# Block diagonals of keys and attention weights written by DMAs, with units passing in four steps

## The edit

Keys are now written once, as a plain tile `kt` of 128 x 512, and four DMAs on SyncE's queue copy its four bands of 32 partitions to the diagonal blocks of `k_diag`, 2 KB to a partition. The weights of both layers are transposed whole into `turned`, and four DMAs likewise fill `at_diag`. The columns of both diagonals are laid out block by block for that, and the matmuls read them with strides. Softmax works in place (`shifted`, `normed` and `weighted` go), and layer 2 has two value tiles. Attention to a unit now comes one step after its scores, so that a unit passes in four steps (layer 1 enters and scores in i, attends in i+1; layer 2 scores in i+2, attends in i+3), and the stages of a step are put in another order on every engine.

```diff
+            def spread_keys(n, u):                       # SyncE
+                sp.wait_ge(k_kept[n], u + 1)
+                wait(sp, scores_out[n], u)
+                for h in range(HEADS):
+                    r = slice(h * ATT, (h + 1) * ATT)
+                    sp.dma_start(in_blocks(k_diag[n])[r, h, :], kt[n][r, :]).then_inc(k_spread[n], DMA)
+            def spread_probs(n, u):
+                sp.wait_ge(turned_ready[n], u + 1)
+                wait(sp, o_out[n], u)
+                for j in range(GROUP):
+                    r = slice(j * FIELDS, (j + 1) * FIELDS)
+                    sp.dma_start(in_blocks(at_diag[n])[r, j, :], turned[n][r, :]).then_inc(at_spread[n], DMA)
+            def step(i):
+                if 0 <= i - 1 < UNITS:
+                    spread_probs(0, i - 1)
+                if i % 2 == 0 and RINGS <= i // 2 + 2 < BLOCKS:
+                    continuous(i // 2 + 2)
+                if i < UNITS:
+                    spread_keys(0, i)
+                if 0 <= i - 2 < UNITS:
+                    spread_probs(1, i - 2)
+                if 0 <= i - 1 < UNITS:
+                    spread_keys(1, i - 1)
...
             def scores(n, u):                            # TensorE
                 wait(pe, q_ready[n], u + 1)
-                wait(pe, k_ready[n], u + 1)
+                pe.wait_ge(k_spread[n], (u + 1) * SPREAD)
...
+                keys = k_diag[n][:, :].rearrange("p (h s k) -> p h s k", h=HEADS, k=FIELDS)
-                                            qt[n][:, s * FIELDS:(s + 1) * FIELDS], k_diag[n][:, s * HD:(s + 1) * HD],
+                                            qt[n][:, s * FIELDS:(s + 1) * FIELDS], keys[:, :, s, :],
...
             def attend(n, u):
-                wait(pe, at_ready[n], u + 1)
+                pe.wait_ge(at_spread[n], (u + 1) * SPREAD)
+                weights = at_diag[n][:, :].rearrange("p (j b q) -> p j b q", j=GROUP, q=FIELDS)
...
             def keys(n, u):                              # ScalarE
                 wait(act, k_out[n], u + 1)
-                for h in range(HEADS):
-                    r = slice(h * ATT, (h + 1) * ATT)
-                    to = k_diag[n][r, :].rearrange("p (s h k) -> p s h k", h=HEADS, k=FIELDS)[:, :, h]
-                    last = nc.scalar.activation(to, by_key(ps_k)[r], ACT.Identity,
-                                                bias=bias[r, 4 * n + 1:4 * n + 2])
-                last.then_inc(k_ready[n], 1)
+                wait(act, k_spread[n], u * SPREAD)
+                nc.scalar.activation(kt[n][:, :], ps_k[:, :], ACT.Identity,
+                                     bias=bias[:, 4 * n + 1:4 * n + 2]).then_inc(k_kept[n], 1)
-            def spread(u):
-                wait(act, turned_ready, u + 1)
-                wait(act, o_out[1], u)
-                for j in range(GROUP):
-                    r = slice(j * FIELDS, (j + 1) * FIELDS)
-                    to = at_diag[1][r, :].rearrange("p (b j q) -> p b j q", j=GROUP, q=FIELDS)[:, :, j]
-                    last = nc.scalar.activation(to, by_key(turned)[r], ACT.Copy)
-                last.then_inc(at_ready[1], 1)
...
-                wait(dve, o_out[n], u)                   # VectorE, in normalise of layer 1
-                for j in range(GROUP):
-                    r = slice(j * FIELDS, (j + 1) * FIELDS)
-                    to = at_diag[n][r, :].rearrange("p (b j q) -> p b j q", j=GROUP, q=FIELDS)[:, :, j]
-                    last = nc.vector.transpose(to, by_key(normed[n])[r])
-                last.then_inc(at_ready[n], 1)
+            def turn(n, u):
+                wait(dve, norm_done[n], u + 1)
+                wait(dve, at_spread[n], u * SPREAD)
+                nc.vector.transpose(turned[n][:, :], probs[n][:, :]).then_inc(turned_ready[n], 1)
```

More of the change, by code:

```diff
@@ L115 @@
 for _i in range(-1, UNITS):
-    FOLDS_BY[_i] = _folded + len(FOLDS_AT.get(_i, [])[0:1])
     _folded += len(FOLDS_AT.get(_i, []))
+    FOLDS_BY[_i] = _folded
 GATHER_COL = []
@@ L192, in build @@
         qt = [sb(f"qt{n}", [P, COLS]) for n in range(2)]
+        kt = [sb(f"kt{n}", [P, COLS]) for n in range(2)]
         k_diag = [sb(f"k_diag{n}", [P, HEADS * COLS]) for n in range(2)]
-        v = [sb(f"v{n}", [P, COLS]) for n in range(2)]
+        v = [[sb(f"v{n}{b}", [P, COLS]) for b in range(n + 1)] for n in range(2)]
         row_max = [sb(f"row_max{n}", [P, UNIT]) for n in range(2)]
@@ L198, in build @@
         row_inv = [sb(f"row_inv{n}", [P, UNIT]) for n in range(2)]
-        shifted = [sb(f"shifted{n}", [P, COLS]) for n in range(2)]
         probs = [sb(f"probs{n}", [P, COLS]) for n in range(2)]
-        normed = [sb(f"normed{n}", [P, COLS]) for n in range(2)]
-        turned = sb("turned", [P, COLS])
+        turned = [sb(f"turned{n}", [P, COLS]) for n in range(2)]
         at_diag = [sb(f"at_diag{n}", [P, GROUP * COLS]) for n in range(2)]
         z = sb("z", [P, COLS])
-        weighted = sb("weighted", [P, COLS])
         logit_part = sb("logit_part", [P, SAMPLES])
@@ L242, in build @@
         q_ready = [sem(f"q_ready{n}") for n in range(2)]
-        k_ready = [sem(f"k_ready{n}") for n in range(2)]
+        k_kept = [sem(f"k_kept{n}") for n in range(2)]
+        k_spread = [sem(f"k_spread{n}") for n in range(2)]
         v_ready = [sem(f"v_ready{n}") for n in range(2)]
@@ L251, in build @@
         norm_done = [sem(f"norm_done{n}") for n in range(2)]
-        turned_ready = sem("turned_ready")
-        at_ready = [sem(f"at_ready{n}") for n in range(2)]
+        turned_ready = [sem(f"turned_ready{n}") for n in range(2)]
+        at_spread = [sem(f"at_spread{n}") for n in range(2)]
         o_out = [sem(f"o_out{n}") for n in range(2)]
@@ L264, in build, with in_blocks @@
         CONSTS = 12
+        SPREAD = GROUP * DMA
+        def in_blocks(t):
+            return t[:, :].rearrange("p (j c) -> p j c", j=GROUP)
         def by_key(t):
@@ L299, in _, with continuous @@
             sp.dma_start(logit_w[:, :], a["logit_w"]).then_inc(layer_loaded, DMA)
-            for b in range(BLOCKS):
+            def continuous(b):
                 wait(sp, ctns_done, 2 * (b - RINGS) + 2)
@@ L305, in _ @@
                              ).then_inc(ctns_loaded[b % RINGS], DMA)
+            def spread_keys(n, u):
[21 more added lines that the diff above has]
+                    spread_keys(1, i - 1)
+            for b in range(RINGS):
+                continuous(b)
+            sp.wait_ge(consts_ready, CONSTS)
+            for i in range(UNITS + 2):
+                step(i)
             for n, part in enumerate((EARLY, LATE)):
@@ L363, in fields_in @@
                 wait(pe, y1_ready, u)
-                wait(pe, fold_done, FOLDS_BY[u - 1])
+                pe.wait_ge(fold_done, FOLDS_BY[u - 1])
                 y = ps_y[0:EMB, 0:Y_COLS].rearrange("p (s f) -> p s f", f=LOOKED)
@@ L414, in scores @@
                 wait(pe, q_ready[n], u + 1)
-                wait(pe, k_ready[n], u + 1)
+                pe.wait_ge(k_spread[n], (u + 1) * SPREAD)
                 wait(pe, shift_done[n], u)
+                keys = k_diag[n][:, :].rearrange("p (h s k) -> p h s k", h=HEADS, k=FIELDS)
                 for s in range(UNIT):
                     g, j = divmod(s, GROUP)
-                    last = nc.tensor.matmul(ps_s[n][j * FIELDS:(j + 1) * FIELDS, g * HD:(g + 1) * HD],
-                                            qt[n][:, s * FIELDS:(s + 1) * FIELDS], k_diag[n][:, s * HD:(s + 1) * HD],
+                    to = ps_s[n][j * FIELDS:(j + 1) * FIELDS, g * HD:(g + 1) * HD]
+                    last = nc.tensor.matmul(to.rearrange("p (h k) -> p h k", h=HEADS),
+                                            qt[n][:, s * FIELDS:(s + 1) * FIELDS], keys[:, :, s, :],
                                             start=True, stop=True, tile_position=(0, j * FIELDS))
@@ L427, in attend @@
                 wait(pe, v_ready[n], u + 1)
-                wait(pe, at_ready[n], u + 1)
+                pe.wait_ge(at_spread[n], (u + 1) * SPREAD)
+                weights = at_diag[n][:, :].rearrange("p (j b q) -> p j b q", j=GROUP, q=FIELDS)
+                values = v[n][u % (n + 1)]
                 for g in range(GROUPS):
@@ L431, in attend @@
                         r = slice(h * ATT, (h + 1) * ATT)
[L432 to L435, removed]
+                        to = ps_o[n][r, g * GROUP_COLS:(g + 1) * GROUP_COLS]
+                        last = nc.tensor.matmul(to.rearrange("p (j q) -> p j q", j=GROUP),
+                                                values[:, g * HD + h * ATT:g * HD + (h + 1) * ATT],
+                                                weights[:, :, g * HEADS + h, :],
                                                 start=False, stop=g == GROUPS - 1, tile_position=(0, h * ATT))
@@ L450, in step @@
             def step(i):
[L451 to L454, removed]
                 pieces = PIECES_AT.get(i, [])
                 folds = FOLDS_AT.get(i, [])
[L457 to L468, removed]
```

(198 more changed lines are left out.)

## The computation

```python
onehot_fields = xx[onehot_i] * onehot_x[..., None]
mh_fields = (xx[mh_i] * mh_x[..., None]).sum(axis=2)
mh_fields = jnp.transpose(mh_fields, (1, 0, 2))
ctns_fields = ctns[..., None] * xy
y = jnp.concatenate([onehot_fields, mh_fields, ctns_fields], axis=1)
y = _attn_block(y, QW1, Qb1, KW1, Kb1, VW1, Vb1, RW1, Rb1)
y = _attn_block(y, QW2, Qb2, KW2, Kb2, VW2, Vb2, RW2, Rb2)
out = jax.nn.sigmoid(y.reshape(y.shape[0], -1) @ logitW.T + logitb)

def _attn_block(y, QW, Qb, KW, Kb, VW, Vb, RW, Rb):
    Q = (y @ QW.T + Qb).reshape(b, f, HEADS, ATT)        # K, V likewise
    Res = y @ RW.T + Rb
    A = softmax(einsum('bqhd,bkhd->bhqk', Q, K), axis=-1)
    O = einsum('bhqk,bkhd->bqhd', A, V).reshape(b, f, HD)
    return relu(O + Res)
```

## Where the time went without the edit

| What | Value |
|---|---|
| median of 3 runs | 1285.13 us |
| the profiled execution: its own time, and the span of its trace | 1285.72 us, 1283.9 us |
| busy over the span: TensorE matmul, VectorE, ScalarE, GpSimd | 1046.1, 993.3, 904.5, 717.4 us |
| stretch 60 to 1284 us (the 64 units): length, TensorE busy, VectorE busy, ScalarE busy | 1224.0, 1023.9, 960.2, 895.3 us |
| mean granted TensorE clock of the span, as a share of full | 0.945 |
| the chain of work that ended last, by engine | ScalarE 37%, TensorE 33%, VectorE 16%, issue 11% |
| softmax of one unit, means: max, subtract, exp, sum, reciprocal, multiply, whole transpose | 690, 692, 630, 679, 253, 697, 711 ns |
| TensorE for all units: weighted values (L433), scores (L419), values (L401) | 163.5, 139.5, 136.6 us |
| all DMA engines, mean busy share in the stretches between 60 and 1120 us | 0.18 to 0.21 |

### One profiled run, no edit

The page is one execution under the profiler, slowest core; times in us unless marked ns, Lnnn a source line. Parts: engine busy times, 40 slices in busy tenths (PEclk is TensorE's granted clock), DMA queues, the critical chain, the costliest instruction groups (busy, mean ns, idle before and its releaser), DMA issues.

```text
span 1283.9 us, 30628 instructions
## 1 busy us (share of the span) xinstructions
PE 1046.1 (81%) x12432; PEld 718.7 (56%) x12432; DVE 993.3 (77%) x1890; ACT 904.5 (70%) x1491; POOL 717.4 (56%) x739
## 2 busy tenths in 40 slices
PE   2568888888888888898788888889888888889886
PEld 2445555556655555565555556556555556556554
DVE  4668888876878978777878888667878988567765
ACT  1147777776677777867777787765777777767885
POOL 6777777772772577771777617773377735510000
PEclk9789899999999999999999999998899999899998
DMA  7211122211111122111222201221111211110000
GB/s 181 27 28 30 26 31 29 31 29 12 29 26 14 22 31 30 28 30 9 27 31 30 27 9 30 27 31 19 13 30 30 27 15 21 23 9 3 1 2 1
DMA packets 27955, 33.62 MB, mean 26 GB/s; under 512 B 13176, under 2 KB 15480, under 8 KB 27688
## 3 DMA queue, kind: packets, MB, share of 16 engines
q0 software_dynamic: 23520, 24.13, 16.5%
q1 hardware_dynamic: 3496, 7.30, 1.7%
q10 hardware_dynamic: 800, 0.24, 0.1%
HBM read 31.61 MB, written 0.00 MB: 25 GB/s over the span
## 4 chain that ended last, share of the span: by engine, by line
ACT 37%; PE 33%; DVE 16%; issue 11%; DMA 1%; ACTq 0%; DVEq 0%
ACT k_diag L575 17%; ACT at_diag L604 11%; PE ps_o L433 8%; PE ps_v L339 6%; PE ps_s L419 5%; PE ps_y L352 5%; PE ps_k L394 3%; DVE row_max L777 3%; DVE shifted L781 3%; DVE at_diag L804 3%; ACT y L610 3%; ACT qt L566 2%; ACT z L610 2%; DVE oh_high L714 2%; PE ps_o L409 1%
## 5 line engine op out<-in xcount | busy, mean ns | idle before, releaser
L326 POOL DMA_INDIRECT rows<-in_xx,idx_all x735 | 717.2, 976 | 435.3 <-issue 220.9
L575 ACT ACTIVATE k_diag<-ps_k,bias 32x512 f32<-32x512 f32 x512 | 346.4, 677 | 66.5 <-PE ps_k L394 61.5
L433 PE MATMUL ps_o<-at_diag,v 128*32 128x128 f32 x4096 | 163.5, 308 | 94.9 <-ACT at_diag L604 89.9
L777 DVE TENSOR_REDUCE row_max<-ps_s 128x16 f32<-128x512 f32 x128 | 88.3, 690 | 189.5 <-PE ps_s L419 176.9
L419 PE MATMUL ps_s<-k_diag,qt 128*32 128x128 f32 x4096 | 139.5, 277 | 71.3 <-ACT qt L566 70.8
L433 PEld LDWEIGHTS ps_o<-at_diag,v 128*32 128x32 f32 x4096 | 125.4, 122 | 113.9 <-issue 111.3
L419 PEld LDWEIGHTS ps_s<-k_diag,qt 128*32 128x32 f32 x4096 | 104.8, 110 | 150.1 <-ACT qt L566 140.4
L804 DVE STREAM_TRANSPOSE at_diag<-normed 32x512 f32<-32x512 f32 x256 | 179.9, 703 | 4.8
L339 PE MATMUL ps_v<-oh_high,oh_low 128*128 128x196 f32 x544 | 141.1, 387 | 51.0 <-DVE oh_high L714 26.7
L561 ACT ACTIVATE counts<-ps_v 128x392 f32<-128x392 f32 x136 | 67.2, 494 | 158.0 <-PE ps_v L339 158.0
L401 PEld LDWEIGHTS ps_v<-w,y 128*128 128x128 f32 x1024 | 134.8, 193 | 64.3 <-issue 64.3
(11 more groups left out here) (55 smaller groups left out, 1129.2 us busy)
## 6 DMA issues: line engine op xcount, KB each, us to landing
rows<-in_xx,idx_all POOLq DMA_INDIRECT x735
table<-in_table SPq DMA_DIRECT2D x1, 3136.0 KB, 15.5
ctns_b<-in_ctns SPq DMA_DIRECT2D x32, 80.0 KB
idx_raw<-in_idx SPq DMA_DIRECT2D x1, 511.5 KB, 4.2
x_all<-in_x SPq DMA_DIRECT2D x1, 511.5 KB, 5.2
w<-in_w SPq DMA_DIRECT2D x1, 256.0 KB, 17.4
lanes<-in_lanes ACTq DMA_DIRECT2D x1, 162.0 KB, 4.4
w<-in_w SPq DMA_DIRECT2D x1, 128.0 KB, 16.9
```

Source lines behind the costliest of these rows:

```text
L326: pool.indirect_dma_start(rows[r][:, t, :], None, a["xx"], bass.IndirectOffsetOnAxis(ap=idx_all[:, col:col + 1].bitcast(U32), axis=0),).th ...
L433: last = nc.tensor.matmul(ps_o[n][r, g * GROUP_COLS:(g + 1) * GROUP_COLS], v[n][:, g * HD + h * ATT:g * HD + (h + 1) * ATT], at_diag[n][:, ...
L575: last = nc.scalar.activation(to, by_key(ps_k)[r], ACT.Identity, bias=bias[r, 4 * n + 1:4 * n + 2])
L777: nc.vector.tensor_reduce(row_max[n][:, :], by_key(ps_s[n]), AX.X, ALU.max).then_inc(max_done[n], 1)
```

## Timing with the edit

Run time went up by 17.6%.

The changed kernel took 1508.24 us (median of 4 runs, 1502.8 to 1524.6) against 1285.82 us before (4 runs): a ratio of 1.1762, 95% interval 1.1656 to 1.1869. The profiled execution took 1503.28 us, with a span of 1501.5 us.

What follows compares the result with a forecast made beforehand. The prediction took TensorE alone, about 15.8 us a step, to bound the steps. From 1285 us it took 175 us of recovered TensorE waits and added 60 us of new waits: 1170 us, range 1095 to 1260 us.

Steps and rivals of the forecast that it cites:

- The relief of ScalarE and VectorE: ScalarE loses three of four key writes and all weight copies, some 420 us; VectorE three of four layer 1 transposes, about 135.
- Only the 175 us that TensorE waited for ScalarE can come back.: TensorE's idle time for weight blocks (83.6 us), queries (67.5) and values (23.9): of ScalarE's 420 us only this is recoverable.
- A hop of 4 us: Latency added for each diagonal filled by DMAs: four issues of 0.41 us and a landing, estimated at 4 us.
- A new wait of about 1 us a step, 60 us: Key projection to scores: about 4 us of matmuls hide one activation and a hop, leaving this new wait.
- the sum: The forecast time: 1285 - 175 + 60 = 1170 us.
- so TensorE alone should bound the steps: In the 64 units' steps, with ScalarE at about 490 and VectorE at 860 us busy, TensorE's 15.8 us sets each step.
- the chain under it: Layer 1 before its next scores: 4.4 us softmax, hop, some VectorE work, about 5 us TensorE; 14 to 16 us.
- The way named to the other side: Sixteen issues a step queue up beside row gathers: hops 8 us, layer 1 chain about 20; slower by over 1%: 0.14.

## Looking back

### Why the prediction was wrong

The prediction was 1170 us, range 1095 to 1260; the kernel took 1508.24 us, 17.6% longer than before. **The cause is one unchanged wait on VectorE.** VectorE writes the continuous fields of the next unit into an input tile of layer 1, and waits until that tile is free; the kernel takes the end of layer 1's attention to an earlier unit as the sign of it. In the old order that attention had ended a step before, and VectorE idled 0.0 us there. The change moves attention one step after the scores, so the sign comes a step later, although the last reader of the tile, the residual, stays in the earlier step and now stands ahead even of the scores there (in the old order behind them). VectorE then stood for 451.0 us, up to 11.4 us at a time, and as it executes its instructions in order, layer 2's finished scores waited behind it. With the wait turned to the scores and nothing else changed the kernel took 1185.17 us; with the wait kept and only moved behind layer 2's transpose, 1184.28 us.

- *The relief of ScalarE and VectorE* was forecast as some 420 and 135 us, leaving about 490 and 860 us busy. That was right: 473.6 and 841.8 us.
- *Only the 175 us that TensorE waited for ScalarE can come back.* This holds for the kernel without the late wait: all but 1.0 us of those waits are gone in it, and it ran 101 us faster than before (1185.17 against 1286.17 us). The gain is the DMAs': with the wait changed and the engines writing the diagonals the kernel took 1308.02 us.
- *A hop of 4 us* (four issues and a landing) was right in size for the attention weights: in the chain of waits of the changed kernel such a hop takes from 811.63 to 815.60 us. Its parts were not: the prediction took 0.41 us for an issue, the least of six single loads of before (0.41 to 0.77 us), and an issue measured about 0.6 us; what it left for the landing was 2.4 us, and the last DMA landed 2.02 us after its own issue began. For layer 2's keys 4 us was too little: 7.3 us in the same step, 7.0 us in the median of units 4 to 59. The Trainium skill, page "DMA: Bandwidth & Descriptors", section "Anatomy of one DMA — SWDGE (gpsimd) path", puts the fixed cost of a DMA at about 2.0 us, for DMAs that GpSimd issues; the chain here shows 2.02 to 2.04 us from the start of the last issue to its landing for SyncE's, which is close.
- *A new wait of about 1 us a step, 60 us*, was too small a term. In the kernel with the wait changed TensorE waits 78.3 us ahead of the scores, and 44.6 and 4.5 us for landings of weights and keys: 127 us. The profile names no releaser for the 78.3 us; that they are the keys' landing is read from their place, since queries and shift had ended earlier there. Part of this was paid back by TensorE itself, whose busy time was 1014.6 us instead of 1046.1 us, a gain for which the sum had no term. So that 1185 us came out near the 1170 us of the sum is in part luck: TensorE's idle time fell by 58 us (237.8 to 180.0 us in the profiled executions), where the sum had 115.
- **The step that failed is "so TensorE alone should bound the steps"**, with the chain under it, layer 1's softmax with "some VectorE work in between". It added up durations along layer 1's data and took every engine to be free when its data was there. It asked neither what VectorE waits for between two pieces of work, nor what of layer 2 stands behind that. What the runs showed in its place is a ring through both layers (layer 1's attention, fields, layer 2's softmax, hop, layer 2's attention, layer 1's attention) that took 22.55 us in the step from 802.54 to 825.09 us and 22.2 us in the mean, against about 15.8 us of TensorE work a step before.
- *The way named to the other side*, hops of 8 us on a crowded queue and 1350 us, had the side and not the cause. Issues do stand behind one another: layer 2's keys waited 3.3 us on SyncE's queue behind the weights' issues, which cost 1.4 us of the ring of 22.55. But the hops of the weights took about 4 us there, the same DMAs with the wait changed gave 1185.17 us, and with all of them replaced by engine writes and the wait kept the kernel was slower still, 1589.61 us.

The Trainium skill, page "Perfetto Trace Analysis", section "Optimization Strategy", says to take the gaps of the engine that matters and to find which semaphore blocks it there. Here this needed a second look: TensorE's gaps named ScalarE (132.0 us), ScalarE's named VectorE (584.6 us), and only VectorE's named the cause, TensorE's own attention (451.0 us).

### What to carry to other kernels

When a stage moves to another step, list every wait on its semaphore, also those that the diff doesn't show: a wait that used its end as a stand-in for an earlier event ("this buffer is free") has moved with it. Wait for the last real reader, or put the waiting instruction behind the work that doesn't need it, since on an in-order engine a wait costs what stands behind it. And a chain that is added up for a pipeline has to follow each engine's order as well as the data.

### What the runs showed of the hardware

- Many 2 KB pieces cost the row gathers little. The DMAs moved 100.84 MB instead of 33.62 MB, and with the wait changed the mean busy share of the DMA engines was 0.39 between 60 and 1160 us; the mean gather on GpSimd went from 976 to 1006 ns, and the packets of its queue took 16.5% of a span of 1283.9 us before and 17.2% of 1194.6 us then, that is 212 and 205 us of every DMA engine for the same 24.13 MB.
- Issuing isn't free: four small issues in a row hold SyncE for 2.4 us and at times 3.4 us, 0.6 to 0.9 us each. The six single loads at the start of the kernel before took 0.41 to 0.77 us each. In the chain read above a hop ends about 2.0 us after the last of its four issues began.
- Idle time slowed TensorE's own work. The granted clock has two levels, 1.2 and 2.4 GHz, and the shares below are means over both. In the changed kernel TensorE waited 3.55 us until 807.11 us; over 809 to 811 us its clock was then granted at 0.50, and two matmuls of a key projection took 1.91 us (808.18 us), where at 1.00 they took 1.02 us (800.66 us). Its matmul busy time was 1121.5 us at a mean granted clock of 0.892, with 380 us of idle time, and 1014.6 us at 0.960 with the wait changed and 180 us of idle time, for the same 12432 matmul records. Of that, 290 and 72 us were worked at the lower level; counted at the upper one, the two busy times come to 976 and 979 us (worked out from the clock's records in the two traces). So the 107 us between them, of the 307 us between the two spans, are the clock's. The Trainium skill, page "TensorE: Matmul & The Clock Gate", section "What's actually happening", says that the gate follows how busy the engine has been; these two traces agree.
